# Decay exponentials written back into their PSUM banks, and a later place for the exponents

**Trace summary.** The page is one execution under the profiler, slowest core; times in us unless marked ns, Lnnn a source line. Parts: engine busy times, 40 slices in busy tenths (PEclk is TensorE's granted clock), DMA queues, the critical chain, the costliest instruction groups (busy, mean ns, idle before and its releaser), DMA issues.

```text
span 12258.1 us, 213526 instructions
## 1 busy us (share of the span) xinstructions
PE 11276.0 (92%) x56300; PEld 7704.4 (63%) x56300; DVE 8834.7 (72%) x15487; ACT 6331.7 (52%) x15566; POOL 5964.3 (49%) x7122
## 2 busy tenths in 40 slices
PE   8999799997999979999799997999979999799997
PEld 5776367663676736776366673667736676366763
DVE  6777577775777757777577785777757777578775
ACT  4555455553555535555355553555535555355553
POOL 5555155551555515555155552555515555155552
PEclk8888888888888888888888788888888888888888
DMA  0000000000000000000000000000000000000000
GB/s 19 2 2 2 18 4 2 2 2 19 4 2 2 2 19 4 2 2 2 19 4 2 2 2 20 3 2 2 2 19 3 2 2 2 20 3 2 2 2 21
DMA packets 35744, 71.54 MB, mean 6 GB/s; under 512 B 4312, under 2 KB 24544, under 8 KB 33248
## 3 DMA queue, kind: packets, MB, share of 16 engines
q1 hardware_dynamic: 34400, 55.83, 1.4%
HBM read 39.04 MB, written 16.78 MB: 5 GB/s over the span
## 4 chain that ended last, share of the span: by engine, by line
PE 74%; issue 14%; DVE 8%; ACT 2%; DVEq 1%; POOL 0%; ACTq 0%; SPq 0%; DMA 0%; POOLq 0%
PE py L588 13%; PE px L489 7%; PE pz L597 6%; PE px L579 6%; PE pz L558 5%; PE py L590 5%; PE pd L513 4%; PE pd L515 4%; PE pd L518 4%; PE pt L531 3%; PE pt L529 3%; PE px L471 2%; PE pd L735 2%; PE px L735 2%; PE pyt L550 2%
## 5 line engine op out<-in xcount | busy, mean ns | idle before, releaser
L1103 DVE SCALAR_TENSOR_TENSOR arena<-pre,conv_w,arena 128x256 f32<-128x256 f32 x4752 | 2585.2, 584 | 67.4 <-ACT arena L802 35.7
L588 PEld LDWEIGHTS py<-xd,mix 128*128 128x128 f32 x16384 | 2156.8, 211 | 301.2 <-issue 213.0
L588 PE MATMUL py<-xd,mix 128*128 128x32 f32 x16384 | 2229.1, 293 | 32.9 <-DVE xd L1145 32.8
L349 POOL TENSOR_TENSOR y<-y,zg 128x256 f32<-128x256 f32 x1024 | 859.4, 839 | 2228.5 <-DVE zg L1214 2175.2
L1156 DVE TENSOR_TENSOR mix<-ebuf,gm 128x1024 f32<-128x1024 f32 x1024 | 1441.7, 1408 | 358.4 <-ACT ebuf L854 191.4
L390 POOL TENSOR_TENSOR arena<-state,ec 128x256 f32<-128x256 f32 x1024 | 708.8, 692 | 1529.8 <-DVE state L1162 1529.6
L489 PE MATMUL px<-ust,w_in 128*128 128x256 f32 x3216 | 1190.3, 492 | 22.2 <-DVE cum L1092 22.2
L518 PEld LDWEIGHTS pd<-cum,sel 96*128 96x128 bf16 x8256 | 742.5, 111 | 708.0 <-issue 381.1
L367 POOL TENSOR_TENSOR dx<-xtok,small 128x256 f32<-128x256 f32 x1024 | 1084.6, 1059 | 109.8 <-ACT xtok L847 109.8
L1162 DVE TENSOR_TENSOR state<-arena,px 64x256 f32<-64x256 f32 x1024 | 434.9, 425 | 954.1 <-PE px L579 934.4
L345 POOL TENSOR_TENSOR y<-y,dx 128x256 f32<-128x256 f32 x1024 | 1097.4, 1072 | 2.9 <-DVE y L1175 2.9
(11 more groups left out here) (228 smaller groups left out, 21696.9 us busy)
## 6 DMA issues: line engine op xcount, KB each, us to landing
arena<-in_x SPq DMA_DIRECT2D x9, 2048.0 KB, 7.7
zg<-in_x SPq DMA_DIRECT2D x64, 256.0 KB, 2.8
out<-br SPq DMA_DIRECT2D x128, 128.0 KB, 1.7
w_in<-in_w_in SPq DMA_DIRECT2D x1, 1296.0 KB
w_out<-in_w_out SPq DMA_DIRECT2D x4, 128.0 KB
expert_w<-in_expert_w SPq DMA_DIRECT2D x1, 512.0 KB
proj_w<-in_proj_w SPq DMA_DIRECT2D x1, 320.0 KB
small<-in_small SPq DMA_DIRECT2D x1, 72.0 KB
```

The costliest lines, as they stand in the source:

```text
L588: mm(py[:, h * HD:(h + 1) * HD], mix[j][:, h, :], xd[j][:, 0, h * HD:(h + 1) * HD], start=True, stop=True, skip_group_check=True)
L1103: ins = v.scalar_tensor_tensor(o, pre[k % 2][:, t, r:r + UT], conv_w[:, i, t, r:r + 1], o, ALU.mult, ALU.add)
```

**Old kernel.**

| what | value |
|---|---|
| time, median of 3 runs | 12062.81 us (12048.22 to 12113.42) |
| span of the profiled execution | 12258.1 us |
| mean granted TensorE clock | 0.832 |
| TensorE busy | 11276.0 us (92%) |
| VectorE busy | 8834.7 us (72%) |
| ScalarE busy | 6331.7 us (52%) |
| GpSimd busy | 5964.3 us (49%) |
| exponential, L854, 1032 times | 1062.3 us, 1029 ns each |
| mix, L1156, 1024 times | 1441.7 us, 1408 ns each |

**Reference program.**

```python
zxbcdt = u @ Wi                                # u: (8, 4096, 128)
z, xBC, dt = split(zxbcdt)                     # 256, 256 + 2*64, 8 heads
xBC = silu(causal_conv4(xBC))                  # -> xh (8 heads x 32), Bm (64), Cm (64)
dt = softplus(dt + dtb)
dA = exp(dt * -exp(Alog))
h = dA_t * h + (dt_t * x_t) * B_t              # state per head: 32 x 64
y = einsum('bhdn,bn->bhd', h, C_t)
y = (y + Dp * xh) * silu(z)
y = y * rsqrt(mean(y * y) + 1e-05) * nw
return y @ Wo
```

**Change tried.** The exponential is written back over its input in `pd`, and `mix_pairs` reads it there. `ebuf` is no longer written in the scan (its memory stays, under another name, for a later stage). ScalarE no longer waits for the mix ahead of the exponential; TensorE waits for it ahead of the exponents instead, as they overwrite `pd`. The two calls of `decays` in a unit move: that for the unit's second chunk from the unit's start to just behind `outputs` of the first chunk, and that for the next unit's first chunk from ahead of `turn_back` to just behind `outputs` of the second chunk.

```diff
@@ -502,10 +502,11 @@
                 project_x(0, 0, (0, 1), x_mm)
                 project_x(0, 0, (2,), bc_mm)
 
-                def decays(k, j, g, q):
+                def decays(k, j, g, m, q):
 
                     p, i = k // NBR % 2, k % NBR
                     pe.wait_ge(cum_ready, HEAD + g + k // NBR + 1)
+                    pe.wait_ge(mix_ready, HEAD + m)
                     pe.wait_ge(ebuf_ready, HEAD + q)
                     part = cum[p][:, j * Q:(j + 1) * Q]
                     for half in range(2):
@@ -532,7 +533,7 @@
                        xbc[k % 2][C, 2, j * Q:(j + 1) * Q], start=True, stop=True,
                        skip_group_check=True).then_inc(pairs_mm, 1)
 
-                decays(0, 0, b * (NG + 1), b * AHEAD)
+                decays(0, 0, b * (NG + 1), b * (2 * NG * NBR), b * AHEAD)
                 pe.wait_ge(x_copied, HEAD + b * (CONVS + 1) + 1)
                 project_x(1, 0, (0, 1), x_mm)
                 pe.wait_ge(bc_copied, HEAD + b * CONVS + 1)
@@ -601,7 +602,6 @@
                     for k in range(BU):
                         n, m = u + k, c + 2 * k
                         p, i = k // NBR, k % NBR
-                        decays(k, 1, g17, a_ + 2 * k + 1)
                         turn_and_pair(k, 1, v_, a_ + 2 * k + 1)
                         if i == 2:
                             pe.wait_ge(staged, HEAD + us + NBR * (p + 2))
@@ -620,16 +620,17 @@
                         if i == 3:
                             pe.wait_ge(cum_exp, HEAD + g17 + p + 2)
                             pe.wait_ge(part_step, (g17 + p + 1) * 5 + 2)
+                        decays(k, 1, g17, m + 1, a_ + 2 * k + 1)
                         add_state(k, 0, m)
                         gate(k, n)
                         if i != 2:
                             project_x_ahead(k)
-                        decays(k + 1, 0, g17, a_ + 2 * k + 2)
                         if k > 0 or not head:
                             turn_back(n - 1)
                         turn_and_pair(k + 1, 0, v_, a_ + 2 * k + 2)
                         add_state(k, 1, m + 1)
                         outputs(k, 1, m + 1)
+                        decays(k + 1, 0, g17, m + 2, a_ + 2 * k + 2)
                         if k > 0 or not head:
                             project_out((k - 1) % NBR, n - 1, False)
                         pe.wait_ge(bc_copied, HEAD + x + k + 3)
@@ -850,8 +851,7 @@
 
                 def decay_exp(m, q):
                     act.wait_ge(decay_mm, HEAD + q + 1)
-                    act.wait_ge(mix_ready, HEAD + m)
-                    af(ebuf[:].rearrange("c h t -> c (h t)"), pd[:], ACT.Exp).then_inc(ebuf_ready, 1)
+                    af(pd[:], pd[:], ACT.Exp).then_inc(ebuf_ready, 1)
 
                 decay_exp(b * (NG * NBR * 2), b * AHEAD)
                 copy_tokens(0, b * (NG * NBR), b * (NG * NBR * 2), b * AHEAD)
@@ -1153,7 +1153,7 @@
                         dve.wait_ge(ebuf_ready, HEAD + q + 1)
                         dve.wait_ge(gm_ready, HEAD + q + 1)
                         dve.wait_ge(y_mm, HEAD + m - 1)
-                        v.tensor_tensor(mix[j][:], ebuf[:], gm[j][:].unsqueeze(1)
+                        v.tensor_tensor(mix[j][:], pd[:].rearrange("c (h t) -> c h t", h=NH), gm[j][:].unsqueeze(1)
                                             .broadcast_to([P, NH, P]), ALU.mult).then_inc(mix_ready, 1)
 
                     def update_state(i, j, m):
```

More of the change, by code:

```diff
@@ L116, in hybrid_kernel @@
         xtok = [sb(f"xtok{i}", [P, XT, P]) for i in range(2)]
-        ebuf = sb("ebuf", [P, NH, P])
+        gate_buf = sb("gate_buf", [P, NH, P])
         gm = [sb(f"gm{i}", [P, P]) for i in range(2)]
@@ L161, in hybrid_kernel @@
         dump = tz[:].rearrange("c j d -> c (j d)")
-        gates = ebuf[:].rearrange("c a (s e) -> c (a s) e", e=NE).rearrange("c (q s) e -> c q s e", q=4)
+        gates = gate_buf[:].rearrange("c a (s e) -> c (a s) e", e=NE).rearrange("c (q s) e -> c q s e", q=4)
         xst = [y5[:, i, 0:P] for i in range(2)]
```

**After the run.** Slower: a run takes 10.7% more time than it did.

The changed kernel took 13363.88 us (median; 13340.89 to 13383.15), the kernel before, measured beside it, 12062.4 us: ratio 1.107, 95% interval 1.104 to 1.110. That is 1,301 us over 512 units, 2.5 us per unit, where the forecast had 0.4. The direction was right, the size far off, and the time lies outside the predicted range.

The account below looks back on a forecast made before the run. TensorE was taken to bound the scan, busy 194.09 of 200 us. An average loss of 0.4 us per unit over 512 units, 205 us, gave 12,270 us; the stated prediction was 12,260 us, between 11,980 and 12,600.

Parts of the forecast that it names:

- That TensorE bounds the scan, and that no work goes away: Whole scan: TensorE busy 194.09 of 200 us, some 3% idle at most; no matmul, exponential or multiplication is taken away.
- That exponential and mix cost about the same in PSUM: Exponential's write into PSUM and mix's read from it: same cost as before, about 1.02 us and 1.23 us.
- That the second chunk's spare time falls slightly below zero: Second chunk, state update to next state matmul: 1.3 us spare vanishes; chain 3.5, near 3.9 with handovers, against 3.7 cover.
- the cover: Second chunk: TensorE's own work from end of outputs to state matmul, 5.0 us less 1.31 for exponents, leaving 3.7.
- That for the first chunk the output projection and the B and C projection cover about as much as the chain needs: First chunk: those two projections about cover exponential, mix and token scaling; no size given.
- That ScalarE's copies come later too: ScalarE's queue: copies, tanh and norms behind a later exponential come later too; no separate time given.
- That TensorE's work stays as long as it was: TensorE over the scan: no matmul goes away; unchanged matmul duration was implied, not stated, at a granted clock of 0.84.
- the way to the faster side: Ahead of output projection: exponents behind outputs fill the bubble, low-clock stretch shortens, 0.3 us per unit gained, 11,900 us; faster 0.22.

**Why the prediction was right in direction and wrong in size.**

The forecast was 12,260 us, slower by 1.6%: exponents that are issued late make the exponential, the mix and the state update late, and the spare time of that chain shrinks to about nothing, for 0.4 us per unit. Measured were 13363.88 against 12062.4 us, 10.7% slower, 2.5 us per unit.

**The main cause** is the place of the exponents behind the outputs, and what the late exponential holds up, not dearer work in PSUM. With the two calls moved and the exponential still sent to SBUF, the kernel took 13683.82 us where the kernel before took 12313.81 on that chip, ratio 1.1105: a loss as large as the whole. Most of the loss hangs on the order in ScalarE's queue. ScalarE's program has the copy of the x projection, the tanh, and further on the copy of the B and C projection behind the exponential of the next unit's first chunk; with the copy of x and the tanh put ahead of that exponential and nothing else altered, the kernel took 12763.91 us, ratio 1.037 instead of 1.107. How much of this is waiting and how much is clock is told below.

Point by point:

- *That TensorE bounds the scan, and that no work goes away.* Right. The matmuls are the same 56,300.
- *That exponential and mix cost about the same in PSUM.* Right on the safe side: 1008 instead of 1029 ns, 1224 instead of 1408.
- *That the second chunk's spare time falls slightly below zero.* The chain was sized right (3.50 us from exponential to state). In the chunk followed in the trace after, the cover was 4.04 us, not 3.7: the state matmul at its start took 0.93 us instead of 0.57, mostly at the lower clock (0.50 granted from 711.0 to 721.2). No wait of TensorE for this chain shows in 1000 us of the scan. This was the one chunk for which the sum had a loss, so the right direction came from terms that it had at nothing or as even, and is in part luck.
- *That for the first chunk the output projection and the B and C projection cover about as much as the chain needs.* Mis-sized. The outputs waited for the scaled tokens 23.1 us in 1000 us of the scan, before 2.2. In one such chunk the exponential began at 749.69 and the scaled tokens were there at 752.88, 3.2 us, and TensorE stood for 1.05 us. The forecast had no sum for this cover. In the trace before, the two projections took 2.17 us (from 734.92) at a granted clock of 0.67; in this chunk they took 1.37 us (749.59 to 750.96) at 1.00, and covered less.
- *That ScalarE's copies come later too.* Named, and given no time: this was the step that failed. The exponents of one unit ended at 706.39, the copy of the B and C projection at 711.00, and TensorE had waited 1.80 us for it. It waited so in both units that take step sizes or sum decays, 47.2 us in 1000 us of the scan, before none that the trace shows. Over a whole span, with both kernels on one chip, these waits came to 422.7 us, 0.8 us per unit: twice the whole loss that was forecast.
- *That TensorE's work stays as long as it was.* Not said, but in the sum, and wrong. On one chip the same matmuls took 11697.6 us instead of 11152.9, at a mean granted clock of 0.821 instead of 0.841. That is 545 of 1,223 us, about 1.1 us per unit; the other 678 are idle time.
- *That the exponents fill the bubble ahead of the output projection* (the way to the faster side). The wait there fell only from 10.6 to 7.1 us in 1000 us, and the clock fell instead of rising.

The clock did not follow the sum of the idle time. With ScalarE's order altered, TensorE was without a matmul for 1486 us of the span, its clock was 0.849, and its matmuls took 11274 us; on another chip these were 1659 us, 0.821 and 11698 us for the changed kernel, and 981 us, 0.841 and 11153 us for the kernel before. So what that reordering gave back was mostly clock: it removed the gaps ahead of the step sizes and the sums, while other gaps grew. Conversely, with the first chunk's exponents put back at their old place, the wait for the copy was gone as well (0.9 us in 1000 us) and only 1111 us of the span were left without a matmul, but the clock was the lowest of all, 0.777, the matmuls took 12171 us, and the kernel took 1.076 of the time before. So taking that wait away gave back 7.0 of the 10.7 points in one order and 3.1 in the other, and the late place of the second chunk's exponents may cost something by itself; no run tests it alone.

The Trainium skill ("TensorE: Matmul & The Clock Gate", section "A second HAM failure mode: psum-queue depth-cycling") tells, for another kernel, of short idle spells between groups of matmuls that make the clock swing between its two levels. The traces agree that it swings: in the changed kernel it was 1.00 (2.4 GHz) from 700.8 to 711.0, a stretch with 2.35 us without a matmul, and 0.50 (1.2 GHz) from 711.0 to 721.2. They do not show that the idle spells alone decide it. In the kernel before, the clock fell to 0.51 at 667.5 behind 3.40 us in which TensorE was busy throughout, and the kernel with ScalarE's order altered had more waits than the changed kernel (88 against 63 in 1000 us) and the higher clock. Which feature of an order sets the clock stays open.

Nor could the exponents have kept their places for nothing. With the exponential written to its banks and both calls at their old places, the kernel took 13194.55 us, ratio 1.072: TensorE waited there for the mix to have read the banks, 652.9 us over the span. One buffer where there had been two costs lead at the old places too. The remaining 3.7% of the kernel with ScalarE's order altered go with the waits for the scaled tokens (28.9 us in 1000 us), the softplus (18.0) and the gate (14.2), but no run took these away, so this last part is read from the trace and not shown.

**What to carry to other kernels.**

Writing a result back over its input saves memory and takes away a buffer: look up how far ahead the producer ran thanks to it, and price every item that stands behind the now late instruction in the queue of its engine, not the dependent chain alone. When TensorE is the bound and its clock moves between two levels, a row's duration is good for its own level only (a set of exponents took 1.31 us in the trace before and 2.67 us in a stretch of the trace after at 0.50): cover measured at the lower level shrinks at the upper one, and idle time cannot be added up as if the busy time stayed.

**What the runs showed of the hardware that I had not expected.**

- The mix was faster with one operand in PSUM. From SBUF it took 1.23 us in some chunks of the trace before and 1.59 to 1.73 us in others, mean 1408 ns; from PSUM its mean was 1221 to 1224 ns in all kernels that read it there. The Trainium skill ("SBUF — State Buffer", section "SBUF: two separate sides") says that a VectorE instruction with two SBUF inputs and a GpSimd instruction that reads SBUF keep each other out of a shared pair of ports; the mix's durations agree.
- GpSimd gained too: its products of tokens and D took 1051 ns before and 691 after on one chip, its sums 1073 and 799. The ports alone do not explain this: the products took 861 ns with only the places moved and the exponential still in SBUF (the mix 1301), and 866 ns with the exponential in PSUM and the places as before. So the order of the work has a share in it, and how large that is was not separated.
- None of this was worth time, as neither engine set the pace: VectorE was busy for 390 us less on that chip, and the kernel was 1,223 us slower.
